# Order of SyncE's transfers in the last stretch: u load, output store, x load

**Profiler page.** One profiled execution on the slowest core, in us unless ns is written; L12 is line 12 of the kernel. 1 busy time (PEld: TensorE's weight loads), 2 busy tenths in 40 slices (PEclk: granted clock), 3 DMA queues, 4 the chain that ended last, 5 costly groups with the idle time before them and its releaser, 6 DMA issues.

```text
span 838.6 us, 16989 instructions
## 1 busy us (share of the span) xinstructions
PE 780.2 (93%) x5996; PEld 725.7 (87%) x5996; DVE 527.5 (63%) x917; ACT 637.2 (76%) x794; POOL 282.0 (34%) x191
## 2 busy tenths in 40 slices
PE   0999979999999999899999999989999999897886
PEld 0999879999999999799999999979999999765654
DVE  7666534259999999444554445455655665676666
ACT  0666657789999998777788787769999999665554
POOL 4334332221112112645555454210000001866664
PEclk9999999999999999999999999989999999999999
DMA  9455463497777675688888888685445444777876
GB/s 222 135 158 176 148 164 142 166 222 159 169 167 173 140 162 158 195 279 260 273 268 275 273 262 275 196 199 121 113 120 125 113 116 143 223 250 247 253 249 190
DMA packets 128985, 160.97 MB, mean 192 GB/s; under 512 B 67288, under 2 KB 94108, under 8 KB 128924
## 3 DMA queue, kind: packets, MB, share of 16 engines
q1 hardware_dynamic: 128924, 160.15, 68.2%
HBM read 109.49 MB, written 50.63 MB: 191 GB/s over the span
## 4 chain that ended last, share of the span: by engine, by line
PE 80%; DMA 12%; DVE 2%; ACT 1%; issue 1%; SPq 1%; POOL 1%; POOLq 0%; ACTq 0%; DVEq 0%
PE ps L946 24%; PE ps L1011 16%; PE ps L1024 15%; DMA out<-x_e 9%; PE ps L993 8%; PE ps L966 6%; PE ps L956 5%; PE ps L937 3%; POOL u_in L471 1%; PE ps L969 1%; SPq L269 1%; DMA u_dram<-u_in 1%; DMA stage<-a_dram 1%; DMA u_in<-u_dram 1%; PE ps L920 1%
## 5 line engine op out<-in xcount | busy, mean ns | idle before, releaser
L471 POOL TENSOR_TENSOR u_in<-u_in,v 128x1152 f32<-128x1152 f32 (+2 forms) x66 | 171.4, 2602 | 191.7 <-DMA u_in<-u_dram 175.8
L564 ACT COPY vc<-v 128x1024 f32<-128x1024 f32 x72 | 170.8, 2372 | 6.3 <-DMA out<-x_e 6.3
L848 DVE TENSOR_TENSOR g<-ps,g 128x512 fp32r<-128x512 f32 (+1 forms) x192 | 125.6, 681 | 73.0 <-ACT g L536 45.7
L1011 PE MATMUL ps<-vc,toepA 128*128 128x128 f32 x1152 | 144.1, 279 | 6.1 <-DVE toepA L802 4.2
L1011 PEld LDWEIGHTS ps<-vc,toepA 128*128 128x128 f32 x1152 | 137.3, 195 | 6.7 <-issue 6.4
L1024 PE MATMUL ps<-toepB,vt 128*128 128x128 f32 x1152 | 140.5, 275 | 0.0
L1024 PEld LDWEIGHTS ps<-toepB,vt 128*128 128x128 f32 x1152 | 134.8, 192 | 0.0
L802 DVE COPY toepA<-stage 64x512 f32<-64x512 f32 x144 | 110.0, 764 | 33.5 <-DMA stage<-a_dram 15.2
L742 DVE TENSOR_TENSOR xl<-ps,xh 96x512 fp32r<-96x512 f32 x64 | 44.0, 687 | 130.4 <-ACT xh L512 130.4
L946 PE MATMUL ps<-wu,xh 97*128 97x288 f32 x512 | 122.8, 305 | 2.4
L946 PE MATMUL ps<-wv,xh 97*128 97x288 f32 x512 | 119.3, 308 | 4.6 <-ACT u_in L517 4.2
(11 more groups left out here) (75 smaller groups left out, 1004.9 us busy)
## 6 DMA issues: line engine op xcount, KB each, us to landing
stage<-a_dram SPq DMA_DIRECT2D x144, 256.0 KB, 4.2
u_in<-u_dram SPq DMA_DIRECT2D x64, 576.0 KB, 5.3
u_dram<-u_out SPq DMA_DIRECT2D x48, 576.0 KB, 3.3
x_e<-in_x_eT SPq DMA_DIRECT2D x64, 192.0 KB, 3.8
out<-x_e SPq DMA_DIRECT2D x64, 192.0 KB, 3.8
u_dram<-u_in SPq DMA_DIRECT2D x16, 576.0 KB, 2.9
x_all<-in_x SPq DMA_DIRECT2D x16, 384.0 KB, 5.3
x_n<-in_x SPq DMA_DIRECT2D x16, 384.0 KB, 5.4
```

Source lines behind the costliest of these rows:

```text
L471: return nc.gpsimd.tensor_tensor(out=tile, in0=tile, in1=v[:, bass.ds(t * NB, NB), start:end], op=ALU.mult)
L564: nc.scalar.copy(vc[n % 2][:], v[:, :, UNIT * n:UNIT * n + UNIT].rearrange("p m c -> p c m")).then_inc(vc_ready, 1)
L848: nc.vector.tensor_tensor(out=low, in0=ps[0:w, bank], in1=high.bitcast(f32), op=ALU.subtract).then_inc(gl_ready, 1)
L1011: last = nc.tensor.matmul(ps[:, SET_BANK[n % 2] + c // NB, (c % NB) * P:(c % NB + 1) * P], toepA[n % 2][:, c], vc[n % 2][:, c], start=(c % ...
```

**Timings so far.**

| What | Value |
| --- | --- |
| Time, median of 3 runs (range) | 843.44 us (840.05 to 843.59) |
| The profiled execution: its time, its span | 840.65 us, 838.6 us |
| TensorE busy, whole span | 780.2 us (93%) |
| Last stretch: SyncE's first and last waiting x load, 27 periods apart | 726.13 us, 831.55 us |
| Last stretch: last transposes of TensorE (L956) start | 830.38 us |
| Last stretch: gate on GpSimd (L471), mean of one | 2.658 us |
| Last stretch: GpSimd idle until a u load landed, over 24 gates | 31.2 us |
| Last stretch: TensorE idle until a gate was done, 21 times | 19.3 us |

**Reference program.**

```python
def srms(x): return x / (norm(x) * d ** -0.5 + EPS)
xn = srms(x)                       # x: 8 images x 64 x 64 x 96, float32
u = silu(xn @ u_w.T + u_b)         # 288 channels
v = silu(xn @ v_w.T + v_b)
out = tno(v, along columns, rpe2 ...) + tno(v, along rows, rpe1 ...)   # Toeplitz products of length 64
out = u * out
return out @ o_w.T + o_b + x
```

**Modification.** In each step of the last stretch SyncE now issues the load of u for step t + 3, then the output of step t - 2, and then x for step t, instead of x for step t + 1 ahead of the output. The x load waits for the output of step t - 4, which used the same buffer; before it waited for that of step t - 3.

```diff
                         if not (first and r == 0) and not (last and r > 0):
                             sp.wait_ge(y_transposed, NCH * STEPS + NCH * t)
                             load_u(1, t + 3, r + 3)
-                        if not (first and r < CH - 1) and not (last and r == CH - 1):
-                            up = (r + 1) // CH
-                            sp.wait_ge(o_stored[1][(r + 1) % CH], 16 * c + 16 * up)
-                            load_xe(1, t + 1, r + 1)
                         if not first or r >= 2:
                             store_out(1, t - 2, r + 2)
+                        if not first:
+                            sp.wait_ge(o_stored[1][r], 16 * c)
+                            load_xe(1, t, r)
```

**Outcome.** New time over old: 0.9741, so faster.

The kernel after the change took 820.7 us (median of 6 runs, 819.08 to 821.39) against 842.48 us before (6 runs): ratio 0.9741, 95% interval 0.9724 to 0.9758, 21.8 us less. The profiled execution has a span of 817.0 us against 838.6 us. The stretch begins as before (transposes of step 1 start at 719.54 us before, 719.61 us after); the transposes of step 31 start at 830.38 us before and 808.86 us after. So the whole gain, 21.6 us of span, falls between these two points.

What follows compares the result with a forecast made beforehand. SyncE's issue order, with x loads waiting for the store issued one step earlier, was taken to bound the last stretch; 31 x 0.28 = 8.7 us saved from 843.4 us was given as about 833.5 us, range 827 to 840.

Steps and rivals of the forecast that it cites:

- the chain of store, wait, x load and store: Last stretch, SyncE: each x load waits for the store issued one step earlier; 27 periods of 3.90 us, removed by the change.
- u as the path to TensorE: Last stretch: u loads come behind SyncE's wait, GpSimd waits for them (31.2 us in all) and TensorE for GpSimd.
- the step after the change, 3.3 us: Last stretch: next limits are TensorE 3.0, GpSimd 2.66 and DMA engines 3.1 us a step; taken as 3.3 us.
- the DMA engines at 3.1 us: Last stretch: 0.98 MB a step on DMA engines taken as full at about 320 GB/s needs 3.1 us.
- The ceiling of 320 GB/s: DMA engines, 0.80 busy at 255 GB/s, were taken to be full at about 320 GB/s.
- the count: Last stretch, 719.5 to 830.4 us: 31 steps of 3.58 us, each 0.28 us shorter, saving 8.7 us.
- the 15 us of the step of 3.1 us: Last stretch: the saving if the step fell to 3.1 us instead of 3.3 us.
- The strongest case against: Last stretch: x lands after over 7 us, VectorE waits, step 3.9 or 4.0 us; 843 to 846 us.
- two whole steps to land, 6.4 us: Last stretch: x load has about two steps, some 6.4 us, until the addition needs it, against 3.4 us to landing.

**Why the kernel got 2.6% faster, and why the forecast of 1.2% was too small.**

**Main cause.** Before, SyncE in each step waited for the output store it had issued last before it could issue x, and the next store stood behind that wait. Stores went strictly one after the other: about 3.5 us of landing plus 0.36 us of issue, 3.90 us a step over 27 steps. SyncE waited 70.6 us for stores in this way, 28 times. The change waits for a store two places older in SyncE's own order. The wait is then met on arrival (each x load follows the output by 0.36 to 0.39 us), and TensorE sets the step at 2.94 us. The time fell from 842.5 to 820.7 us. Putting just a wait for the newest store back into the changed kernel gave 877.4 us, with 4.98 us a step.

How many steps SyncE's loop leaves between a store and the wait for it explains the five kernels. The bound is worked out as (median landing of the store + issues from the wait to the next store) / steps that the loop covers; measured is the mean distance of SyncE's x loads:

| Kernel | Steps | Bound, us a step | Measured, us a step | Time, us |
| --- | --- | --- | --- | --- |
| changed, plus wait for the newest store | 1 | (4.2 + 0.9) / 1 = 5.1 | 4.98 | 877.4 |
| before | 1 | (3.4 + 0.4) / 1 = 3.8 | 3.90 | 842.5 |
| output moved ahead of x, x still for t+1 | 2 | (5.2 + 0.9) / 2 = 3.0 | 3.21 | 826.6 |
| x for step t, still ahead of the output | 2 | (4.4 + 0.4) / 2 = 2.4 | 2.93 | 820.7 |
| full change | 3 | (4.1 + 0.9) / 3 = 1.7 | 2.99 | 820.7 |

In the last two the bound lies under the 2.94 us of TensorE, so TensorE decides. (In the full change the x loads run a little behind TensorE, by the round told below in the last of these points.) In the first three the measured step comes within about 0.2 us of the bound. The step of x alone already gives the whole gain; the order alone gives two thirds of it.

**Right: what bounded the stretch and what the change removes.** The forecast said that the chain of store, wait, x load and store set the pace and that the change takes it off. The runs confirm it. The Trainium skill, "DMA: Bandwidth & Descriptors", section "Anatomy of one DMA — SWDGE (gpsimd) path", says that DMA engines do not wait on semaphores and that any such wait happens on the issuing sequencer. The trace agrees: before, SyncE issued nothing for 2.6 us of each 3.9 us step (mean of 27), from the u load to the x load that waited for the store.

**Incomplete: u as the path to TensorE.** The forecast told the cost as u loads standing behind the wait. That is how it showed in the waits (GpSimd idle for u 31.2 us, then 8.8 us). But with the u loads alone issued by ScalarE the kernel took 853.4 us. TensorE's wait for GpSimd fell from 19.3 to 2.7 us, and VectorE waited 44.3 us for x instead. The wait holds back u, x and output together; u was only the first to be missed. The Trainium skill, "DMA: Bandwidth & Descriptors", section "Issuing engines are not separate DMA queues", says that another issuing engine brings no DMA engines of its own. No run here tests that: in the windows of that run from 730 to 820 us the DMA engines were 0.65 to 0.84 busy, so they were not the limit.

**Wrong: the step after the change, 3.3 us.** This is the failed term: the step came out at 2.98 us, TensorE's own 2.94 and one pause. The forecast put TensorE at 3.0 us (2.94 measured), the DMA engines at 3.1 us, and then added 0.2 us because "shares close to one are not reached smoothly". But nearly full DMA engines held nothing up here: from 730 to 795 us the share was 1.02 at 326 GB/s, with TensorE never idle. With the x load cut to one of its 96 rows, the ratio to before was 0.9742 (interval 0.9710 to 0.9773), against 0.9741 with all of x loaded, so no cost of the full DMA engines shows. The ceiling of 320 GB/s, drawn from 255 GB/s at a share of 0.80, was too low as well: with the output projection cut from 7 to 3 matmuls a step, 357 GB/s were seen over 15 us. The Trainium skill, "DMA: Bandwidth & Descriptors", section "Specifications", gives about 358 GB/s as the limit for one core, as half of what a stack of memory delivers to two. Here a single core ran: the 357 GB/s of that run lie just under the figure, but single slices of 2.45 us in it read up to 377 GB/s, so it does not show up as a hard limit.

**Wrong: the count.** The forecast took 31 steps of 3.58 us from 719.5 to 830.4 us. But the transposes at 719.5 us are those of step 1, so it is 30 steps of 3.69 us. The corrected sum is 30 x (3.69 - 2.98) = 21.3 us, with 2.98 us the mean of the 30 steps after (719.61 to 808.86 us, one stall included). At the forecast's own 3.3 us the right count would have given 30 x 0.39 = 11.7 us in place of 8.7. So the size of the step cost about 10 us (6 of them the added 0.2 us) and the count 3 us of the 13 us between the sum's 8.7 us and the measured 21.8. The forecast's own sum does not come out either: 843.4 less 8.7 is 834.7 us, and the 833.5 us given stand for 9.9 us, a little towards the 15 us of the step of 3.1 us.

**The strongest case against did not come, but it was near.** It had x, issued late, landing after more than 7 us on nearly full DMA engines and VectorE holding the step at 3.9 us. The forecast gave x two whole steps to land, 6.4 us. But x goes out 0.37 us behind a store and must be there before the 0.70 us addition that feeds the store two steps later, so of two steps of 2.94 us it has 4.8 us. The landing was 4.6 us (median). VectorE did wait for x, 12 times and 5.7 us in all, and for 24 us the x loads followed one another at 3.04 us a step; what reached TensorE was one pause of 0.62 us. The x load just fitted, with 1.6 us less to spare than the forecast gave it. With x for step t but still issued ahead of the output, the time was the same 820.7 us and VectorE waited for x only 0.6 us: there x does not stand behind the sum just made.

**What to carry to other kernels.**

On an engine that issues transfers in program order, count how many rounds of its loop lie between a store and the wait for that store: the step can't be shorter than the landing time plus the issues, divided by that count. By this count more buffers alone wouldn't help while the wait names the newest store (no run here changed their number); loading one step later into a buffer whose store is older can be free. Count the rounds through other engines too: here load, addition, store and the next load behind it came to 3.04 us a step beside TensorE's 2.94. And where the next limit is a busy engine that the trace shows without gaps (here 96 matmuls in 15 us), take that rate for the step after. Nearly full DMA engines call for a margin only where a landing gets longer than the time that its transfer has; here a margin of 0.2 us a step was wrong.

**What the runs showed of the hardware.**

- A DMA share of 1 in the profile is not a ceiling. It read up to 1.06, and the rate reached 340 GB/s with all work in place and 357 GB/s with the output projection cut from 7 to 3 matmuls a step, from 576 KB and 192 KB transfers on one queue. In the kernels before and after, rate and share rose together (0.80 at 255 GB/s, 1.02 at 324); in the run with fewer matmuls the share was still 1.05 at 357.
- The landing time of a 192 KB store (median) does not follow the rate alone: 3.4 us before, at about 250 GB/s; 4.1 us after, at 326 GB/s; 5.2 us with only the output moved ahead of x, at 295 GB/s; 4.2 us with the wait for the newest store put back, at 190 GB/s. In the last two the store mostly goes out 0.5 to 0.6 us behind a 576 KB u load; before it goes out 0.36 us behind an x load, and after the change some 2 us behind a u load. That the place behind the u load costs the time is likely and was not tested by itself. A wait that looks covered at the old landing time can bind again at the new one, as it did with the output moved ahead of x.
